# Order of PE and ScalarE work at the start and the end of the tile loop of a sparse graph attention kernel

## What was changed

Three edits. DVE reduces 20 instead of 19 tiles in front of the loop, and one instead of two in step 0; from step 1 on the same tiles are reduced in the same steps. PE transposes the first tile's keys and adjacency columns behind the fourth query unit instead of behind the fifth, and ACT copies them ahead of the fifth unit's result. In step 33 ACT leaves out the scaling of two done tiles; they are scaled in step 34, one behind the magnitudes and one behind the exponentials of the last tile, and the one that stood there goes behind the copy of the probabilities.

```diff
@@ -303,9 +303,9 @@
         HD = D // 2
         half_bank = (bank[5][0:R, 0:HD], bank[7][0:R, 0:HD])
         key_bank = (bank[0], bank[1])
-        FIRST = 19
-        TREES = ({0: [FIRST, FIRST + 1]} | {i: [FIRST + i + 1] for i in range(1, 8)}
-                 | {i: [FIRST + i - 2] for i in range(11, 15)} | {i: [FIRST + i - 6] for i in range(19, 23)})
+        FIRST = 20
+        TREES = ({i: [FIRST + i] for i in range(8)}
+                 | {i: [FIRST + i - 3] for i in range(11, 15)} | {i: [FIRST + i - 7] for i in range(19, 23)})
         LIST_AT = {2: 7, 3: 15, 4: 23}
         STEPS = 5
         COUNTS = 28
@@ -512,13 +512,11 @@
                 load_adj(t)
             pool.wait_ge(gather_zeroed, 2)
             pool.wait_ge(index_ready, 2 * CH)
-            for t, units in ((16, 23), (17, 25), (18, 27)):
+            for t, units in ((16, 23), (17, 25), (18, 27), (19, 29)):
                 gather_keys(t - 16)
                 gather_adj(t - 16)
                 pool.wait_ge(v_ps, units)
                 load_adj(t)
-            gather_keys(KD - 1)
-            gather_adj(KD - 1)
             for i in range(3):
                 for t in trees_of(i):
                     load_adj(t)
@@ -674,15 +672,14 @@
                     spread_slots(1)
             pe.wait_ge(v_sb, UNITS)
             pe.wait_ge(u_sb, 1)
-            for u in range(AHEAD):
-                if u == 3:
-                    pe.wait_ge(wide_sum_sb, DC)
-                    nc.tensor.matmul(bank[6][:, :], sel_rest, rest_sum, start=False, stop=True).then_inc(spare_ps, 1)
-                if u >= 2:
-                    pe.wait_ge(q_sb, u - 1)
-                project(u, bank[4 + u % 2])
-            pe.wait_ge(q_sb, AHEAD)
-            pe.wait_ge(spare_sb, VD)
+            def front_units(first, last):
+                for u in range(first, last):
+                    if u == 3:
+                        pe.wait_ge(wide_sum_sb, DC)
+                        nc.tensor.matmul(bank[6][:, :], sel_rest, rest_sum, start=False, stop=True).then_inc(spare_ps, 1)
+                    if u >= 2:
+                        pe.wait_ge(q_sb, u - 1)
+                    project(u, bank[4 + u % 2])
 
             def keys(t):
                 pe.wait_ge(key_gathered[t % KD], (t // KD + 1) * (16 * CH))
@@ -744,8 +741,12 @@
                                               start=(c == 0), stop=(c == CH - 1))
                     mm.then_inc(pv_ps, 1)
 
+            front_units(0, AHEAD - 1)
+            pe.wait_ge(spare_sb, VD)
             keys(0)
             adj_transposes(0)
+            front_units(AHEAD - 1, AHEAD)
+            pe.wait_ge(q_sb, AHEAD)
             scores(0)
             for i in range(T + 1):
                 b, step = list_step(i)
@@ -905,7 +906,7 @@
                 nc.scalar.activation(qT[:, nb % QB, a, 0:n], ps[:, 0:n], ACT.Identity, bias=u_col[:, a:a + 1]
                                      ).then_inc(q_sb, 1)
 
-            for u in range(AHEAD):
+            def front_copy(u):
                 copy_q(u, bank[4 + u % 2])
                 if u == 2:
                     act.wait_ge(spare_ps, 1)
@@ -968,19 +969,26 @@
                 nc.scalar.activation(y_buf[0:R, t % YB, :], y_buf[0:R, t % YB, :], ACT.Identity, bias=shift[0:R, t:t + 1],
                                      scale=rstd[0:R, t:t + 1]).then_inc(fin_sb, 1)
 
+            for u in range(AHEAD - 1):
+                front_copy(u)
             copy_keys(0)
             copy_adj(0)
+            front_copy(AHEAD - 1)
             for i in range(T + 1):
                 late = finish_of(i)
+                if i == T - 2:
+                    held, late = late, []
                 if i <= LAST_QUERY:
                     copy_keys(i + 1)
                 if i < T:
                     sizes(i)
                     if i == T - 1:
-                        finish(late.pop(0))
+                        finish(held.pop(0))
                     if LAST_QUERY < i < T - 1:
                         copy_keys(i + 1)
                     exps(i)
+                    if i == T - 1:
+                        finish(held.pop(0))
                 if i + 1 < T:
                     copy_adj(i + 1)
                 if i < T - 1 and sqrt_of(i):
@@ -990,6 +998,8 @@
                 u = q_unit(i)
                 if u is not None:
                     copy_q(u, bank[7])
+                if i == T - 1:
+                    finish(late.pop(0))
                 if i >= T - 1:
                     roots(i, sqrt_of(i))
                 for t in late:
```

## What the kernel has to compute

```python
q = x @ Wq.T + bq;  k = key @ Wk.T + bk;  v = value @ Wv.T + bv
scores = (q @ k.T) / sqrt(4096) * adj
scores = where(abs(scores) < 1e-5, -1e9, scores)
prob = softmax(scores, axis=-1)
out = layernorm(x + (prob @ v) @ Wm.T + bm)
```

## Where the time went without the edit

| | before |
|---|---|
| median of 3 runs | 458.02 us (454.87 to 459.25) |
| time of the profiled execution | 456.42 us |
| its span in the trace | 454.6 us |
| mean granted TensorE clock | 0.991 |
| PE busy | 434.4 us (96%) |
| DVE busy | 318.5 us (70%) |
| ACT busy | 190.7 us (42%) |
| POOL busy | 244.7 us (54%) |
| share of PE in the chain that ended last | 67% |

### One profiled run, no edit

The page is one execution under the profiler, slowest core; times in us unless marked ns, Lnnn a source line. Parts: engine busy times, 40 slices in busy tenths (PEclk is TensorE's granted clock), DMA queues, the critical chain, the costliest instruction groups (busy, mean ns, idle before and its releaser), DMA issues.

```text
span 454.6 us, 5651 instructions
## 1 busy us (share of the span) xinstructions
PE 434.4 (96%) x1536; PEld 245.7 (54%) x1536; DVE 318.5 (70%) x923; ACT 190.7 (42%) x448; POOL 244.7 (54%) x251
## 2 busy tenths in 40 slices
PE   8999999999999988999999999999999999999982
PEld 5444444444444445565666555566656566666651
DVE  0348553796456807798999878879889678847775
ACT  1233422333333243434454454454554545455573
POOL 3100002202670027688777787777777777777730
PEclk9999999999999999899999999999999999999997
DMA  8999999999999999999957999968999759657763
GB/s 314 383 233 265 288 283 292 214 298 243 299 321 328 290 284 299 234 241 266 294 168 214 299 288 316 328 193 263 275 293 351 231 160 315 197 168 217 230 194 120
DMA packets 34693, 119.25 MB, mean 262 GB/s; under 512 B 6767, under 2 KB 7023, under 8 KB 32610
## 3 DMA queue, kind: packets, MB, share of 16 engines
q0 software_dynamic: 18480, 70.45, 61.1%
q1 hardware_dynamic: 12866, 28.51, 17.3%
q10 hardware_dynamic: 3312, 19.89, 11.0%
HBM read 139.78 MB, written 17.56 MB: 346 GB/s over the span
## 4 chain that ended last, share of the span: by engine, by line
PE 67%; POOL 11%; issue 8%; DMA 5%; DVE 4%; ACT 3%; POOLq 0%; DVEq 0%; ACTq 0%
PE bank L583 24%; PE bank L593 14%; PE bank L712 8%; PE bank L736 7%; DMA key_g<-key,index 5%; POOL v_g L481 5%; PE bank L693 4%; POOL adj_g L492 4%; PE bank L634 3%; PE bank L646 3%; POOL key_g L470 3%; PE bank L723 1%; PE bank L703 1%; POOL big L461 1%; PE bank L627 1%
## 5 line engine op out<-in xcount | busy, mean ns | idle before, releaser
L593 PE MATMUL bank<-big,M 128*128 128x472 f32 (+1 forms) x288 | 122.2, 551 | 0.3 <-ACT y_buf L858 0.3
L583 PE MATMUL bank<-y_buf,big 128*128 128x512 f32 x256 | 111.6, 594 | 0.7 <-ACT y_buf L880 0.7
L481 POOL DMA_INDIRECT v_g<-table,index x70 | 74.0, 1058 | 35.8 <-issue 20.4
L470 POOL DMA_INDIRECT key_g<-key,index x70 | 72.7, 1039 | 21.4 <-issue 20.2
L492 POOL DMA_INDIRECT adj_g<-adj_cols,index x70 | 70.8, 1012 | 21.4 <-issue 21.4
L461 POOL DMA_DIRECT2D big<-adj_tiles x35 | 19.9, 569 | 112.7 <-PE bank L583 70.7
L583 PEld LDWEIGHTS bank<-y_buf,big 128*128 128x128 f32 x256 | 48.1, 190 | 59.4 <-issue 57.9
L593 PEld LDWEIGHTS bank<-big,M 128*128 128x128 f32 x288 | 52.3, 191 | 46.6 <-issue 44.5
L712 PE MATMUL bank<-keyT,qT 128*118 128x256 f32 x280 | 67.5, 384 | 4.2 <-DVE score L1253 2.3
L1076 DVE TENSOR_TENSOR big<-big 128x1888 bf16<-128x1888 bf16 x35 | 39.9, 1140 | 41.7 <-DMA big<-adj_tiles 41.7
L712 PEld LDWEIGHTS bank<-keyT,qT 128*118 128x118 f32 x280 | 51.1, 184 | 26.4 <-issue 13.6
(11 more groups left out here) (124 smaller groups left out, 501.4 us busy)
## 6 DMA issues: line engine op xcount, KB each, us to landing
big<-adj_tiles POOLq DMA_DIRECT2D x35, 944.0 KB, 13.3
x_buf<-x SPq DMA_DIRECT2D x35, 256.0 KB, 4.5
out<-y_buf SPq DMA_DIRECT2D x34, 256.0 KB, 3.8
big<-valueT ACTq DMA_DIRECT2D x8, 1024.0 KB, 10.9
big<-xT SPq DMA_DIRECT2D x7, 944.0 KB, 9.2
table<-qT ACTq DMA_DIRECT2D x5, 1024.0 KB, 14.3
table<-y_buf ACTq DMA_DIRECT2D x3, 1024.0 KB, 17.1
big<-xT ACTq DMA_DIRECT2D x2, 944.0 KB, 10.1
```

Of the source, the lines that this page charges most:

```text
L470: pool.indirect_dma_start(key_g[:, b, c, :], None, key, bass.IndirectOffsetOnAxis(index[:, t, c:c + 1], 0), bounds_check=N - 1, oob_is_err ...
L481: pool.indirect_dma_start(v_g[:, b, c, :], None, table, bass.IndirectOffsetOnAxis(index[:, t, c:c + 1], 0), bounds_check=N - 1, oob_is_err ...
L583: mm = nc.tensor.matmul(bank[4 + t % 2][:, :], col_buf[nb % 2][:, d, k * P:(k + 1) * P], G[:, d, :], start=(d == 0), stop=(d == DC - 1))
L593: mm = nc.tensor.matmul(ps[:, 0:n], M[:, d, a * P:(a + 1) * P], xT_buf[nb % 2][:, d, 0:n], start=(d == 0), stop=(d == DC - 1))
```

## Forecast, written ahead of the run

PE was taken to bound the kernel on both sides of the loop's start, the last tile's softmax chain its end. +3.1 - 2.3 - 1.2 - 1.1 = -1.5 us took 458.0 to 456.5 us, range 453.8 to 459.3 us.

## Timing with the edit

The edit cost 0.93% of the run time.

The kernel became slower. After the change it takes 461.15 us (median of 13 runs, 458.3 to 462.87), beside 456.44 us for the kernel before (13 runs, 454.87 to 459.25): a ratio of 1.0093, 95% interval 1.0066 to 1.012, or 4.2 us more. The profiled execution took 459.29 us with a span of 457.5 us, 2.9 us longer than the span before, so it is one of the shorter ones of its kernel.

A forecast was written before the change was run, and what follows sets the result against it.

The forecast's parts named there:

- within 1%: Whole kernel: time within 1% of before, chance 0.88; faster by over 1% had 0.07, slower by over 1% 0.05.
- The price of the tree in front: Ahead of query unit 3: the twentieth tree, 3.1 us long, comes back in full as a PE wait, +3.1 us.
- TensorE's wait of 2.34 us for VectorE in the loop: Ahead of the scores of tile 2: with one tree less in step 0 this wait goes, -2.3 us.
- The first tile's keys transposed ahead of the last front unit: Before the first scores: unit 4 hides ACT's copies and the wait of 1.17 us goes, -1.2 us.
- The end: Last tile's softmax chain: ACT takes magnitudes without first scaling two done tiles; nearly all of 1.2 us saved, -1.1 us.
- Adding up the gains: Whole kernel: the terms add in full, +3.1 - 2.3 - 1.2 - 1.1 = -1.5 us.

## Looking back

### Why the prediction was wrong

The main cause of the measured outcome is the twentieth tree's place ahead of the sum of the values. TensorE needs that sum ahead of its fourth query unit (unit 3), and it came 6.6 us later: 3.1 us for the tree itself and 3.5 us in which VectorE waited for that tile's adjacency rows. Shown by three runs: without the extra tree, but with the two other edits, the kernel ran at 0.9994 of before; with the extra tree alone at 1.0131; and with all three edits but the sum made ahead of the tree at 1.000. That the data is a part of its own is shown by a fourth: with the load of that tile issued 6.9 us earlier the change took 457.35 us, a ratio of 1.0028. The prediction was 456.5 us, 1.5 us less than before, with 453.8 to 459.3 us as its range; the kernel takes 461.15 us, by the ratio 4.2 us more than before. Its start was 458.0 us, a median of 3 runs, where 13 runs gave 456.44 us; that hides 1.6 us of the 5.7 us by which the forecast of the change was off. The measured ratio, 1.0093, still lies in the "within 1%" that was given 0.88, but with the other sign than the forecast, so this says nothing for its steps.

- **The price of the tree in front, forecast as +3.1 us, is the term that failed.** It was sized by the busy time of one tree (3.1 us), on the assumption that its data would be there; the sum came 6.6 us later. The transfer was issued at 137.82 us and landed 20.45 us later, at 158.3 us, while VectorE was free at 154.8 us. In the kernel before the same rows are used only inside the loop, so their late landing is nobody's wait and shows in no row of waits. But it could have been read ahead of the prediction: there the load was issued at 136.33 us and took 25.5 us, so it landed 7 us behind the point at which the tree was to start. The profile page's median of 13.3 us from issue to landing for these loads averages over stages; those issued from 130 to 154 us took a median of 24.0 us, at a DMA busy share of 1.03 to 1.04. The forecast also took TensorE to be waiting for the sum already, by 0.38 us; that was the wait of a weight load, and the matmuls behind it had none.
- **The lower clock in front, for which the forecast's sum has no term, cost time on balance.** TensorE stood still for 6.28 us, not 3.1, and behind it the granted clock was 0.56 on average for 5 us. In the kernel before the scores behind the loop's wait of 2.34 us took 2.95 us at a granted clock of 0.64, against 1.99 us for the same eight matmuls at the loop's start, at 1.00. The matmuls behind the wait in front took 2.3 us longer (0.8 us up to the start of the query unit and 1.5 us in it); the loop gave back about 1.1 us on its slow scores and 0.6 us more by tile 3. So about 0.6 us of it remained.
- **TensorE's wait of 2.34 us for VectorE in the loop, forecast to go,** went. Together with the slow matmuls 3.1 us came back there: the lag of 7.54 us at the first scores is 4.4 us when the attention weights of tile 1 are transposed.
- **The first tile's keys transposed ahead of the last front unit, forecast as -1.2 us**, gave 1.4 us in front: without the extra tree the first product of scores starts at 169.37 us instead of 170.74.
- **The end, the scaling of two done tiles moved behind the last tile's magnitudes, forecast as -1.1 us**, gave 1.14 us between the last product and the last scaling in the trace. From there to the end of the span the kernel took 4.7 us, not 4.1, so about half of it reached the end; why is not shown.
- **Adding up the gains was a third error, one that the loss hid.** The prediction let every microsecond that TensorE wins ahead of the loop reach the end. Without the extra tree the kernel had won 1.4 us in front and 1.1 at the end was to come, yet it ran as fast as before. With the sum made first it was 4.9 us ahead at tile 2 and its ratio was still 1.000. GpSimd issues six gathers per tile, each about 1.0 us and 0.3 us of issue, 7.9 us in all, and a step of TensorE's loop takes 8.0 us on average (246.5 us from tile 2 to tile 33); a tile load adds 0.9 us to GpSimd's. From 220 to 420 us GpSimd never idles for more than the 0.3 us ahead of an instruction, so TensorE's lead is spent in waits for gathered keys, with the sum made first 6.6 us instead of 2.8. With 27 of the 210 gathers left out of both, the kernel before took 453.76 us and the one with the sum made first 448.19 us; by their ratios to the kernel before they differ by 5.8 us, where with all gathers they had not differed: about the lead that had been lost. Both leave out work and so show only where the time goes. Key gathers landed no sooner after their issue there (medians of 4.9 and 5.3 us, against 4.5 and 5.2), which points to their issue and not to the traffic.

A delay in front isn't caught the way a gain is. The late sum also delays the copy that releases GpSimd's first gather of values (169.49 instead of 166.50 us), and TensorE frees the first value buffer late, so that the ninth gather of values starts at 195.60 instead of 191.84 us: the engine without slack starts its row late as well. Over five kernels the start of this ninth gather and that of the product of scores of tile 33 move together, in us against the kernel before: 8.9 and 8.1 with the extra tree alone; 3.8 and 3.2 with the change; 1.3 and 0.7 with the change and the earlier load; -1.4 and -1.8 with the sum made first; -1.6 and -0.7 without the extra tree. That GpSimd carries the loss to the end is read from these traces; no run delayed GpSimd alone.

The trace shows 2.9 us of the 4.2 us, as its execution is one of the shorter ones. The rest may be executions in which the rows of tile 19 land later: in the run with the tree alone VectorE waited 7.40 us for them and TensorE 10.23 us. That is an inference, as only the profiled executions have their waits on record.

### What to carry to other kernels

Work moved ahead needs its data ahead as well: before it is priced by its busy time, read when its load is issued and how long loads take in that very stretch (here 25.5 us, beside a median of 13.3 us for the whole span), since a landing that nobody waits for yet shows in no list of waits, but does in the list of DMA issues. Within one engine put what another engine waits for first: the same three edits cost 4.2 us with the extra tree ahead of the sum and nothing with it behind. And where two engines are both without gaps, look at both before a gain on one is counted: here a lead of TensorE of 4.9 us at tile 2 ended in a ratio of 1.000 with all gathers issued. Busy time plus issue time, window by window, shows it (38.9 and 11.7 of 50 us), where the page's 54% for GpSimd hides it.

### What the runs showed of the hardware

Issuing a 944 KB load 6.9 us earlier, on DMA engines with a busy share of 1.02 to 1.04 from 120 to 170 us, brought its use forward by only 1.75 us: its time from issue to landing grew to about 25.6 us. The load of tile 19, issued in the same place, took 20.5 us after the change, 24.1 us in the kernel with the sum made first and 24.4 us with the extra tree alone, one traced execution each. Without the extra tree, a wait of TensorE of only 1.50 us near the end of the loop (4.03 us busy in the 6 us from 430 to 436) was followed by four matmuls in 3.45 instead of 1.88 us, at a mean granted clock of 0.57 from 436 to 440 us (0.66 from 435 to 440); behind the wait of 6.28 us after the change it was 0.56 from 165 to 170 us. In the kernel before, the clock was 0.50 from 184 to 186 us behind the wait of 2.34 us, and 1.00 from 160 to 175 us around the wait of 1.17 us ahead of the first scores. The load issued 6.9 us earlier made the wait of 6.28 us 1.5 us shorter (4.77 us), and the mean clock from 160 to 170 us rose from 0.66 to 0.83.
